# Group 0's context, keys and queries among the experts' blocks, and layer 0's steps in other slots

## The chip, the cores and the metric

One core of a Trainium2 chip. The time is the device time of one execution in microseconds; lower is better. Three executions of the kernel before took 925.92 us in the median (925.82 to 934.65).

## What is computed

Two layers over x and a context, both 32 x 128 x 128 in fp32. `_L0_xattn_ref` is a gated linear attention of 8 heads with a norm per head, `_L0_ffn_ref` a mixture of 8 experts, each token sent to two of them. `_L1_xattn_ref` is softmax attention with 16 heads of 64, `_L1_ffn_ref` a small MLP.

```python
x = x + _L0_xattn_ref(_layernorm(x, axis=-1), ctx_1024, ctx_1024, ...)
x = x + _L0_ffn_ref(_layernorm(x, axis=-1), ...)     # top 2 of 8 experts, relu, weighted sum
x = x + _L1_xattn_ref(_layernorm(x, axis=-1), ctx_1024, ctx_1024, ...)
x = x + _L1_ffn_ref(_layernorm(x, axis=-1), ...)
```

## The kernel before

Work goes in groups of four sequences, 512 tokens each, eight groups. Each engine's program is written out by hand as one loop after another, and semaphores join them.

**Layer 0's attention** runs in iterations t = -2 to 7 of eight slots k. Slot k of iteration t has one half-sequence's work U = 8t + k: TensorE makes scores (L1696) and decay (L1684, L1686), ScalarE its exponential (L795), VectorE the product (`weigh`, L1162), TensorE the outputs (L1707). Around it stand steps of other groups: f = t + 1 gets its gates, p = t - 1 its `head_norm` in four parts, affine and residual (POOL, L561 to L567), q = t - 2 its moments (L1124 to L1128), `rsqrt(1, q)` (POOL, L533 to L539), normalisation (L736), turning (`tokens2`), router `logits` (L1732) and `choose` (L1203 to L1218); r = t - 3 its `rank`, `slots` and the sends. A send (`send`, L574) is one indirect DMA of POOL that scatters 128 tokens into their experts' regions in DRAM (`routed`); eight belong to a group. POOL issues them in its program's order among its other steps.

**The experts** take 23 blocks of 512 rows. Blocks 0 to 7 are the first of each expert; the later ones follow a table, known only when all is routed. SP loads weights (L452, L453) and rows (L456), fills the experts' tails with zeros (L420, two DMAs a block) and stores outputs (L460), all in one queue; at block 8 it waits for the table and all sends. TensorE turns the rows, multiplies up and down in three passes of split fp32r (L1626 to L1628), and turns the output.

**Layer 1** takes steps K of 16 a group, two to a quarter of its score work M. A group's context is turned and split in high and low (L984, L1483), its query too (L736, L993, L1488); sixteen projections J a group (keys and queries by turns of four, evacuated at L969) run eight steps ahead of their scores (L1866). The table `job` gives each result in turn one of two PSUM banks. POOL fetches the experts' outputs for each group (L633), combines them, and scales probabilities (L663).

## Time and profile before

| | us |
|---|---|
| median of the runs | 925.92 |
| profiled execution | 925.26 |
| its span, first to last instruction | 923.4 |
| TensorE busy (matmul) | 836.5 (91%) |
| VectorE, ScalarE, POOL busy | 605.3, 581.7, 457.3 |
| layer 0's weighings, first to last start | 34.9 to 227.3 |
| experts' matmuls | 257.2 to 426.5 |
| first scores of layer 1 | 442.7 |

The page gives one execution. The span is cut into 40 slices of 23 us in which digits give busy tenths. Idle time of an engine costs only where something waits for it, so the stretches between the stages are read with the chain of waits.

### The profile page before, as it was taken

The numbers are of one execution on the slowest core, as the hardware profiler recorded it, in microseconds if no ns is written. First come the engines' busy times: TensorE is split into PE (matmuls) and PEld (weight loads), VectorE is DVE, ScalarE is ACT, GpSimd is POOL, SyncE is SP. The second block draws the span as 40 slices with busy tenths as digits, with TensorE's granted clock in tenths as the row PEclk, the third lists the DMA queues.
The fourth block names the chain that finished last, engine by engine and source line by source line (L and its number), as shares of the span: only waits on it lengthen the run. The fifth ranks groups of instructions, "written<-read, shape, count | busy, mean of one in ns | idle before, by whom it ended". The sixth has DMA issues, their size and how long they took to land.

```text
span 923.4 us, 18833 instructions
## 1 busy us (share of the span) xinstructions
PE 836.5 (91%) x6221; PEld 606.8 (66%) x6221; DVE 605.3 (66%) x1531; ACT 581.7 (63%) x1868; POOL 457.3 (50%) x503
## 2 busy tenths in 40 slices
PE   2699989999369699997899999999999999999996
PEld 1345544544247588885687777777777777777774
DVE  3566877676747575663476767667676676666774
ACT  3566655554337466664666677776867768677664
POOL 3234567655432235572555646366474564743341
PEclk9987775555569899998999999999999999999999
DMA  6201110000246536651100000010100101000000
GB/s 176 102 13 47 38 44 29 21 21 21 89 136 200 149 126 180 175 160 63 30 5 18 5 12 14 4 41 5 32 16 5 38 7 29 19 2 13 1 13 23
DMA packets 51520, 49.03 MB, mean 53 GB/s; under 512 B 8272, under 2 KB 37984, under 8 KB 51424
## 3 DMA queue, kind: packets, MB, share of 16 engines
...
## 4 chain that ended last, share of the span: by engine, by line
PE 57%; DVE 4%; issue 2%; ACT 1%; DMA 1%; SPq 0%; POOL 0%; DVEq 0%
PE bank L1632 10%; PE pair L1866 7%; PE bank L1943 7%; PE bank L1626 7%; PE bank L1957 6%; PE bank L1628 6%; PE bank L1627 6%; DVE fzone L1474 2%; PE bank L1917 2%; PE pair L1626 2%; PE pair L1628 2%; PE pair L1627 2%; PE bank L1925 1%; DMA fzone<-routed 1%; PE bank L1932 1%
## 5 line engine op out<-in xcount | busy, mean ns | idle before, releaser
L977 ACT ACTIVATE fzone<-pair,fzone 128x128 f32<-128x128 f32 x512 | 182.1, 383 | 79.8 <-DVE fzone L1459 79.8
L663 POOL TENSOR_TENSOR fzone<-fzone 128x512 f32<-128x512 f32 x128 | 132.9, 1040 | 148.8 <-DVE fzone L1464 148.2
L1632 PE MATMUL bank<-ident,fzone 128*128 128x128 f32 x884 | 146.8, 292 | 38.9 <-ACT fzone L736 17.6
L1632 PEld LDWEIGHTS bank<-ident,fzone 128*128 128x128 f32 x884 | 108.5, 149 | 78.6 <-ACT fzone L736 20.6
L977 ACT ACTIVATION_READ_ACCUMULATOR fzone<-pair,fzone 128x1 f32 x512 | 114.3, 223 | 0.0
L574 POOL DMA_INDIRECT routed<-fzone,idx x64 | 65.5, 1023 | 94.1 <-issue 82.9
L1469 DVE COPY fzone<-bank 128x512 f32<-128x512 f32 x128 | 88.4, 691 | 27.6 <-PE bank L1632 26.6
L1422 DVE SCALAR_TENSOR_TENSOR rzone<-bank,rzone 128x512 fp32r<-128x512 f32 x92 | 63.4, 691 | 59.7 <-ACT rzone L918 59.1
L1459 DVE TENSOR_REDUCE fzone<-pair 128x4 f32<-128x512 f32 x128 | 82.3, 685 | 19.8 <-PE pair L1866 19.7
L633 POOL DMA_INDIRECT fzone<-yout,gidx x64 | 62.7, 980 | 63.0 <-issue 46.9
L918 ACT ACTIVATE rzone<-bank 128x512 fp32r<-128x512 f32 x92 | 55.0, 597 | 49.6 <-PE bank L1628 49.4
L1162 DVE TENSOR_TENSOR fzone<-pair,fzone 128x512 f32<-128x512 f32 x64 | 44.2, 690 | 60.4 <-ACT fzone L795 41.9
L969 ACT ACTIVATE fzone<-bank 128x512 f32<-128x512 f32 x128 | 77.2, 603 | 9.0 <-PE bank L1628 5.4
L1696 PE MATMUL pair<-fzone 32*128 32x256 f32 x256 | 74.2, 588 | 3.8 <-DVE fzone L1162 3.5
L1866 PE MATMUL pair<-fzone 64*128 64x128 f32 x1024 | 74.4, 285 | 0.7 <-issue 0.7
L1943 PEld LDWEIGHTS bank<-fzone 128*64 128x64 f32 x1024 | 54.6, 137 | 28.1 <-DVE fzone L1474 15.4
L1943 PE MATMUL bank<-fzone 128*64 128x128 f32 x1024 | 70.0, 279 | 1.9 <-issue 0.6
L1016 ACT ACTIVATE fzone<-bank,f_cols 128x512 f32<-128x512 f32 x56 | 43.6, 778 | 43.5 <-PE bank L1917 43.5
L1866 PEld LDWEIGHTS pair<-fzone 64*128 64x128 f32 x1024 | 62.2, 187 | 12.0 <-issue 10.6
L1957 PE MATMUL bank<-wo,fzone 128*128 128x128 f32 x512 | 67.9, 276 | 0.4 <-DVE fzone L1479 0.4
L1479 DVE COPY fzone<-bank 128x512 f32<-128x512 f32 x64 | 43.9, 685 | 31.5 <-PE bank L1943 31.3
L1957 PEld LDWEIGHTS bank<-wo,fzone 128*128 128x128 f32 x512 | 62.2, 192 | 0.8 <-DVE fzone L1479 0.8
...
## 6 DMA issues: line engine op xcount, KB each, us to landing
fzone<-in_L_ffn_w_dram SPq DMA_DIRECT2D x46, 256.0 KB, 3.0
fzone<-routed SPq DMA_DIRECT2D x23, 256.0 KB, 4.0
yout<-fzone SPq DMA_DIRECT2D x23, 256.0 KB, 4.2
routed<-fzone SPq DMA_DIRECT2D x17, 256.0 KB, 3.3
fzone<-in_ctx_dram SPq DMA_DIRECT2D x16, 256.0 KB, 3.2
fzone<-in_x_dram SPq DMA_DIRECT2D x8, 256.0 KB, 3.0
out_dram<-fzone SPq DMA_DIRECT2D x7, 256.0 KB, 2.4
routed<-fzone,idx POOLq DMA_INDIRECT x64, 2.3
```

Of the source, the lines that this page charges most:

```text
L663: gp.tensor_tensor(pr[Q % 4], pr[Q % 4], pm[Q % 4][:, 2, :].unsqueeze(2).to_broadcast([P, HQ, P]), ALU.mult).then_inc(p_ready.sem, 1)
L969: sc.activation(dst[:, J % 4, :], ring("proj", J), ACT.Copy).then_inc(ring_free[bank_of("proj", J)], 1)
L977: last = sc.activation(pr[Q % 4][:, c, :], ABANK[i][:, P * c:P * c + P], ACT.Exp, bias=m[:, 0, c:c + 1], accum_out=m[:, 1, c:c + 1])
L1459: v.reduce_max(pm[(2 * M + i) % 4][:, 0, :], heads4(ABANK[i]), AX, negate=True).then_inc(a_max.sem, 1)
L1469: v.tensor_copy(flat(pts[i]), PTB[:, :]).then_inc(pts_ready.sem, 1)
L1626: pe.matmul(o, lh, rh, start=start, stop=False)
L1627: pe.matmul(o, lh, rl, start=False, stop=False)
L1632: last = pe.transpose(dst[:, P * b:P * b + P], src[:, b, :], ident[:])
L1696: last = pe.matmul(pair[:, i, 0:2 * P], cT[g % 2][part, b, :], qm[g % 2][part, b].rearrange("p h i -> p (h i)"), start=True, stop=True)
L1866: last = pe.matmul(ABANK[i][:, P * c:P * c + P], qt[U % 2][part, c, cols], kt[U % 2][part, c, cols], start=True, stop=True)
L1943: last = pe.matmul(dst[D1 * i:D1 * i + D1, P * c:P * c + P], vv[M % 3][:, 2 * c + i, :], pts[i][:, c, :], start=True, stop=True)
L1957: last = pe.matmul(HACC[:, P * b:P * b + P], ot[M % 2][:, c, :], wo[:, HQ * half + c, :], start=(M % NM == 0 and c == 0), stop=(half == 1 ...
```

## The change

- Group 0's context is loaded ahead of block 8, turned and split in block 7, and its eight keys (`KEYS_0`) are projected there, into the banks TB0 and HB, ahead of block 8's tokens. Its query is normalised in blocks 21 and 22 and turned in block 22. The last block's output is turned within layer 1's first steps.
- Group 1's query and the projections on it come two steps later (`SECOND` = 13), its fetches three steps later, each behind one scaling.
- SP fills tails from block 2 on instead of block 1, and at block 8 issues the weights ahead of the wait for the last sends.
- In layer 0, residual, moments, `rsqrt`, normalisation, tokens, logits, `choose`, rank, slots and sends of a group move ahead by one to nine slots, parts of the head norm by one.

```diff
@@ -303,20 +304,38 @@
 
         RING = [TB0, TB1]
         job = {}
+
+        KEYS_0 = [0, 1, 2, 3, 8, 9, 10, 11]
+        KBANK = [TB0, HB]
+        turn_of = {J: i for i, J in enumerate(KEYS_0 + [J for J in range(NJ) if J not in KEYS_0])}
+
+        SECOND = 13
+
+        def query_step(g):
+            return SECOND if g == 1 else 11
+
+        def projections(K):
+            if SECOND - 1 <= K <= SECOND + 2:
+                return {SECOND + 1: [K + 7, K + 8], SECOND + 2: [K + 8]}.get(K, [])
+            J = K + 2 * AHEAD
+            return [J] if 0 <= J < NJ and J not in KEYS_0 else []
+
         for K in range(-NK, NJ + NK):
             M, g, k = K // 2, K // NK, K % NK
             if K % 2 and 0 <= M < NS:
                 job["val", M] = len(job)
-            if 0 <= K + 2 * AHEAD < NJ:
...
+            if k == 1 and 0 < g + 1 < NG:
                 job["ctx", g + 1] = len(job)
             if k == 7 and 0 <= g - 1 < NG - 1:
                 job["mlp_x", g - 1] = len(job)
             if k == 9 and 0 <= g - 1 < NG - 1:
...
-            if k == 11 and 0 <= g + 1 < NG:
+            if k == query_step(g + 1) and 0 < g + 1 < NG:
                 job["query", g + 1] = len(job)
+            if K == SECOND:
+                job["proj", K + 7] = len(job)
...
@@ -434,10 +459,10 @@
                     sp.wait_ge(x1_ready.sem, x1_ready.at(NG - 1))
                     sp.wait_ge(prefilled, 16 * (E0 + 1))
                 if i == E0:
+                    sp.wait_ge(tails_filled, 16 * E0)
+                    load_ctx(0)
+                    load_ctx(1)
                     sp.wait_ge(table_ready, 1)
...
                     first_rows_sent(i)
+                elif i == E0:
+                    for g in range(NG - 3, NG):
+                        sp.wait_ge(sent[g % 3].sem, sent[g % 3].at(g // 3))
                 sp.dma_start(xs[i % 2], rows.rearrange("o (p c) d -> p (o c) d", p=P)).then_inc(r_in[i % 2].sem, 16)
 
             def store_block(i):
...
                 if i < NB:
                     load_block(i)
-                if 1 <= i <= E0 // 2:
-                    fill_tails(i - 1)
-                if i == E0:
-                    load_ctx(0)
-                    load_ctx(1)
+                if 2 <= i < E0 // 2 + 2:
+                    fill_tails(i - 2)
...
@@ -577,33 +602,31 @@
             for t in range(-2, NG):
                 for k in range(SLOTS):
                     f, n, p, q, r = t + 1, t + 2, t - 1, t - 2, t - 3
+                    if k < SLOTS - 1 and 0 <= r < NG:
+                        send(r, k + 1)
                     if 0 <= q < NG and k == 0:
-                        residual0(q)
-                    if k >= 1 and 0 <= r < NG:
-                        send(r, k - 1)
-                    elif k == 0 and 0 <= r - 1 < NG:
-                        send(r - 1, SLOTS - 1)
+                        rsqrt(1, q)
                     if 0 <= f < NG and k == 1:
                         masked_queries(f)
-                    if 0 <= q < NG and k == 2:
-                        rsqrt(1, q)
                     if t == -1 and k == 3:
                         constants()
-                    if 0 <= n < NG and k == 5:
+                    if 0 <= n < NG and k == 3:
                         rsqrt(0, n)
                     if 0 <= f < NG and k == 6:
                         spread_rows(f)
+                    if 0 <= p < NG and k == 6:
+                        affine(p)
                     if 0 <= p < NG and k == 7:
-                        affine(p)
-
...
+                    if 0 <= q < NG and k == 7:
+                        send(q, 0)
+
+
             rsqrt(1, NG - 2)
-            for k in range(4):
+            for k in range(1, 5):
                 send(NG - 3, k)
             rsqrt(1, NG - 1)
-            for k in range(4, SLOTS):
+            for k in range(5, SLOTS):
...
@@ -696,13 +719,15 @@
             for K in range(-NK, NJ):
                 g, k = K // NK, K % NK
                 f, n = (K + 4) // NK, (K + 4) % NK
+                if f == 0:
+                    n = K + 1 if -1 <= K <= 8 else 12 if K == 10 else -1
                 if k == 4 and 0 <= g - 1 < NG:
                     rsqrt(3, g - 1)
-                if K % 2 == 0 and 1 <= f + 1 < NG:
+                if K % 2 == 0 and 1 < f + 1 < NG:
                     prepare(f + 1, n)
                 if 0 <= K < NJ:
                     scale_probs(K)
-                if K % 2 == 1 and 1 <= f + 1 < NG:
+                if (K % 2 == 1 or f == 0) and 1 <= f + 1 < NG:
...
@@ -848,23 +873,21 @@
                     elif k == 1:
                         if 0 <= f < NG:
                             softplus(f)
-                    elif k == 3:
                         if 0 <= q < NG:
                             normalise1(q)
+                    elif k == 3:
...
+
+            def queries_first(b):
+                act.wait_ge(ln_rstd[2].sem, ln_rstd[2].at(0))
+                last = sc.activation(xg[:, b, :], x2[0][:, b, :], ACT.Identity, bias=nbias[2][:, b:b + 1],
+                                     scale=rstd[2][:, b:b + 1])
+                if b == G - 1:
+                    last.then_inc(xg_ready.sem, 1)
 
 
...
@@ -951,8 +998,17 @@
                 i, c = u // FC, u % FC
                 if c == 0 and i + 1 < NB:
                     weight_high(i + 1)
+                if i == E0 - 1 and c == 0:
+                    context_high(0)
+                if i == E0 - 1 and c == 1:
+                    for J in KEYS_0:
+                        keys_first(J)
                 if c == 1 and i + 1 < NB:
                     tokens_high(i + 1)
+                if FC * (NB - 2) + 2 <= u < FC * (NB - 2) + 2 + G:
+                    queries_first(u - FC * (NB - 2) - 2)
+                if i == NB - 1 and c == 3:
+                    query_high(0)
...
@@ -1349,35 +1397,38 @@
                     if 0 <= U < SLOTS * NG:
                         weigh(U)
                     if k == 0 and 0 <= r < NG:
-                        slots(r)
                         choose(r, 1)
-                    if k == 1 and 0 <= q < NG:
-                        moments1(q)
-                    if k == 2 and 0 <= f < NG:
-                        gate_rows(f, 0)
+                    if k == 1 and 0 <= n < NG:
+                        moments0(n)
+                    if k == 2:
+                        if 0 <= f < NG:
+                            gate_rows(f, 0)
+                        if 0 <= p < NG:
+                            head_norm(p, 0)
                     if k == 3:
                         if 0 <= f < NG:
                             gate_rows(f, 1)
                         if 0 <= p < NG:
-                            head_norm(p, 0)
+                            head_norm(p, 1)
                     if k == 4:
-                        if 0 <= n < NG:
-                            moments0(n)
                         if 0 <= p < NG:
-                            head_norm(p, 1)
+                            head_norm(p, 2)
+                        if 0 <= q < NG:
+                            choose(q, 0)
                     if k == 5:
                         if 0 <= f < NG:
                             joined_rows(f)
                         if 0 <= p < NG:
-                            head_norm(p, 2)
-                    if k == 6 and 0 <= p < NG:
-                        head_norm(p, 3)
-                    if k == 7 and 0 <= q < NG:
-                        choose(q, 0)
+                            head_norm(p, 3)
...
@@ -1712,7 +1765,7 @@
                 pe.wait_ge(oT_ready.sem, oT_ready.at(g, b + 1))
                 pe.wait_ge(hs_ready.sem, hs_ready.at(g, b))
                 if g >= 2:
-                    pe.wait_ge(dve_rank.sem, dve_rank.at(g - 2 if b == G - 1 else g - 3, 1))
+                    pe.wait_ge(dve_rank.sem, dve_rank.at(g - 2 if b >= 2 else g - 3, 1))
                 for i in range(2):
...
@@ -1752,8 +1805,6 @@
                     if 0 <= U - 1 < SLOTS * NG:
                         outputs(U - 1)
                     if k == 0:
-                        if 0 <= r < NG:
-                            rank(r)
                         if 0 <= f < NG:
                             gates(f)
                     elif k == 1:
@@ -1762,15 +1813,18 @@
                     elif k in (3, 5, 7):
                         if 0 <= t < NG:
                             turn_outputs(t, k // 2 - 1)
-                    if k == 4:
+                    if k == 2:
                         if 0 <= q < NG:
                             tokens2(q)
-                    elif k == 5:
+                    elif k == 3:
                         if 0 <= q < NG:
                             logits(q)
+                    elif k == 5:
                         if 0 <= f < NG:
                             turn_floors(f)
                     elif k == 6:
+                        if 0 <= q < NG:
+                            rank(q)
                         if 0 <= n < NG:
...
@@ -1821,25 +1874,55 @@
             def turn_out(i):
                 pe.wait_ge(yT_ready.sem, yT_ready.at(i))
                 pe.wait_ge(yo_ready.sem, yo_ready.at(i - 1))
-                turn(TB1, ysb[i % 2]).then_inc(y_turned.sem, 1)
+                if i == NB - 1:
+                    pe.wait_ge(low_0, 2)
+                turn(rows_bank(i), ysb[i % 2]).then_inc(y_turned.sem, 1)
...
+
+            def key_first(J):
+                i, cols = turn_of[J], slice(P * (4 * (J // 8) + J % 4), P * (4 * (J // 8) + J % 4) + P)
+                if i == 0:
+                    pe.wait_ge(split_low, 3)
+                    pe.wait_ge(low_0, 1)
+                    pe.wait_ge(xsl_ready.sem, xsl_ready.at(E0 - 1))
+                pe.wait_ge(keys_0, max(i - 1, 0))
+                split(KBANK[i % 2], w_hi[1][:, cols], w_lo[1][:, cols], flat(cTh[0]), flat(cTl[0]),
+                      True, True).then_inc(u_done.sem, 1)
+
...
 
             tokens(0)
-            for u in range(FC * NB + FC + 1):
+            for u in range(FC * NB + 3):
                 i, c = u // FC, u % FC
                 if u < FC * NB:
                     up(u)
+                if i == E0 - 1 and c == 0:
+                    context_first()
+                if i == E0 - 1 and c == 1:
+                    for J in KEYS_0:
+                        key_first(J)
+                    pe.wait_ge(keys_0, len(KEYS_0))
                 if c == 1 and i + 1 < NB:
                     tokens(i + 1)
                 if 3 <= u < FC * NB + 3:
                     down(u - 3)
+                if i == NB - 1 and c == 3:
+                    query_first()
                 if c == 0 and i >= 2:
...
@@ -2025,8 +2107,10 @@
                         turn_probs(M - 1, 1)
                     if 0 <= M < NS:
                         values(M)
-                    if 0 <= K + 2 * AHEAD < NJ:
-                        project(K + 2 * AHEAD)
+                    for J in projections(K):
+                        project(J)
+                    if K == -3:
+                        turn_out(NB - 1)
                     if 0 <= u < NG:
                         inner(u, c)
                     if 0 <= g - 1 < NG:
...
                             outer(g - 2)
-                    if 0 <= g + 1 < NG:
+                    if 0 < g + 1 < NG:
                         if k == 1:
                             context(g + 1)
-                        elif k == 11:
+                        elif k == query_step(g + 1):
                             query(g + 1)
+                    if K == SECOND:
+                        project(K + 7)
                     if 0 <= M - 1 < NS:
                         weighted(M - 1)
 
```

How instructions move on the engines. First VectorE in iteration 7 of layer 0 (L1162, in the new program L1210, is the weighing; L1183 and L1184, now L1231 and L1232, are the third part of the head norm; L1209 to L1218, now L1257 to L1266, are `choose`). Before:

```order
L1162 TENSOR_TENSOR fzone<-pair,fzone 128x512
L1183 TENSOR_REDUCE fzone<-fzone 128x32
L1184 TENSOR_SCALAR fzone<-fzone 128x32
L1162 TENSOR_TENSOR fzone<-pair,fzone 128x512
...
L1209 TENSOR_TENSOR fzone<-fzone 128x4
L1211 MAX_INDEX fzone<-fzone 128x8 x4
L1213 CAST fzone<-fzone 128x8
L1214 TENSOR_TENSOR oh<-expert_no,fzone 128x32
L1215 TENSOR_TENSOR oh<-expert_no,fzone 128x32
L1218 TENSOR_TENSOR chosen<-oh 128x32
```

And with the change:

```order
L1210 TENSOR_TENSOR fzone<-pair,fzone 128x512
L1231 TENSOR_REDUCE fzone<-fzone 128x32
L1232 TENSOR_SCALAR fzone<-fzone 128x32
...
L1257 TENSOR_TENSOR fzone<-fzone 128x4
L1259 MAX_INDEX fzone<-fzone 128x8 x4
L1261 CAST fzone<-fzone 128x8
L1262 TENSOR_TENSOR oh<-expert_no,fzone 128x32
L1263 TENSOR_TENSOR oh<-expert_no,fzone 128x32
L1266 TENSOR_TENSOR chosen<-oh 128x32
L1210 TENSOR_TENSOR fzone<-pair,fzone 128x512
```

`choose` stood behind the last weighing of the iteration and now stands in one slot with the third part of the norm. Second, POOL at the end of layer 0 (L567, now L592, is the residual, L574, now L599, the sends, L533 to L539, now L558 to L564, the `rsqrt` of group 6 and then of group 7). Before:

```order
L567 TENSOR_TENSOR x<-fzone 128x512
L574 DMA routed<-fzone,idx 37376x128
L533 TENSOR_TENSOR rstd<-mv,small 128x4
...
L539 TENSOR_TENSOR nbias<-nbias,small 128x4
L574 DMA routed<-fzone,idx 37376x128 x4
L533 TENSOR_TENSOR rstd<-mv,small 128x4
...
L539 TENSOR_TENSOR nbias<-nbias,small 128x4
L574 DMA routed<-fzone,idx 37376x128 x20
```

And with the change:

```order
L592 TENSOR_TENSOR x<-fzone 128x512
L599 DMA routed<-fzone,idx 37376x128
L558 TENSOR_TENSOR rstd<-mv,small 128x4
...
L564 TENSOR_TENSOR nbias<-nbias,small 128x4
L599 DMA routed<-fzone,idx 37376x128 x4
L558 TENSOR_TENSOR rstd<-mv,small 128x4
...
L564 TENSOR_TENSOR nbias<-nbias,small 128x4
L599 DMA routed<-fzone,idx 37376x128 x19
```

The one send behind the residual was the last of group 4 and is now the first of group 5; behind the `rsqrt` of group 7 stand 19 sends instead of 20. Third, TensorE between the last down-projection and the first scores (L1866). Before:

```order
L1628 MATMUL pair<-rzone 128x512
L1632 MATMUL bank<-ident,fzone 128x128 x8
L1626 MATMUL bank<-rzone,wk_h 128x512
L1627 MATMUL bank<-rzone,wk_h 128x512
...
L1628 MATMUL bank<-rzone,wk_l 128x512
L1632 MATMUL bank<-ident,fzone 128x128 x4
L1626 MATMUL bank<-rzone,wq_h 128x512
L1627 MATMUL bank<-rzone,wq_h 128x512
...
L1628 MATMUL bank<-rzone,wq_l 128x512
L1866 MATMUL pair<-fzone 128x128 x8
```

With the change there, first in block 7 (L1685 turns, L1679 to L1681 are the three passes):

```order
L1685 MATMUL bank<-ident,fzone 128x128 x4
L1679 MATMUL bank<-rzone 128x512
L1680 MATMUL bank<-rzone 128x512
L1681 MATMUL bank<-rzone 128x512
L1679 MATMUL bank<-rzone,wk_h 128x512
L1680 MATMUL bank<-rzone,wk_h 128x512
...
L1681 MATMUL bank<-rzone,wk_l 128x512
L1685 MATMUL bank<-ident,fzone 128x128 x4
L1679 MATMUL pair<-rzone 128x512
```

and then at the start of layer 1 (L1949 is scores):

```order
L1681 MATMUL pair<-rzone 128x512
L1679 MATMUL bank<-rzone,wq_h 128x512
L1680 MATMUL bank<-rzone,wq_h 128x512
L1681 MATMUL bank<-rzone,wq_l 128x512
...
L1681 MATMUL bank<-rzone,wq_l 128x512
L1685 MATMUL bank<-ident,fzone 128x128 x4
L1679 MATMUL bank<-rzone,wq_h 128x512
...
L1681 MATMUL bank<-rzone,wq_l 128x512
L1949 MATMUL pair<-fzone 128x128 x8
```

The eight turns and four key projections ahead of the query's turn are gone from the start; eight key projections stand behind the second up-projection of block 7.

## Rows read from the trace of the kernel before

**Rows 1.** The page's part 2: granted clock of TensorE in 40 equal slices, in tenths.

```profile
PEclk9987775555569899998999999999999999999999
```

**Rows 2.** Windows: us, busy (x) of PE, PEld, DVE, ACT, POOL; PEclk, DMA share, GB/s.

```profile
179.00:206.00 27.00, 27.00 (x178) 13.21 (x170) 17.63 (x64) 13.60 (x37) 16.12 (x17) 0.50 0.06 21
256.00:267.00 11.00, 8.87 (x28) 6.59 (x28) 7.12 (x17) 5.04 (x9) 4.22 (x4) 0.71 0.09 31
281.00:305.00 24.00, 23.93 (x117) 18.82 (x116) 18.31 (x37) 17.65 (x33) 5.90 (x6) 1.00 0.69 194
426.50:442.70 16.20, 10.69 (x37) 7.03 (x37) 2.08 (x3) 7.93 (x15) 3.90 (x4) 0.79 0.21 65
```

**Rows 3.** The chain of waits round the first gap: start, us, what.

```profile
310.92 2.61 DMA routed<-fzone,idx
...
316.09 5.41 DMA fzone<-routed
```

**Rows 4.** TensorE's timeline, the first turns of blocks 2 and 8: start, us, idle before.

```profile
272.67 1.12 PE L1632 MATMUL bank<-ident,fzone 128*128 128x128 f32 x4 [6.07 <-DMA fzone<-routed]
...
321.55 1.12 PE L1632 MATMUL bank<-ident,fzone 128*128 128x128 f32 x4 [7.28 <-DMA fzone<-routed]
```

**Rows 5.** POOL's timeline from the end of layer 0: start, us, line, idle before.

```profile
244.84 0.21 POOL L533 TENSOR_TENSOR rstd<-mv,small 128x4 f32<-128x4 f32 x1
...
250.45 0.96 POOL L574 DMA_INDIRECT routed<-fzone,idx  x1 [2.38 <-issue]
...
259.11 0.96 POOL L574 DMA_INDIRECT routed<-fzone,idx  x1 [1.78 <-issue]
...
261.88 0.97 POOL L574 DMA_INDIRECT routed<-fzone,idx  x1 [1.81 <-issue]
```

**Rows 6.** The chain of waits in the second gap.

```profile
434.31 1.64 ACT fzone L736 x4
...
438.71 0.47 PE bank L1626
...
439.88 0.23 PE bank L1627
...
442.73 1.18 PE pair L1866 x16
```

**Rows 7.** The page's parts 5 and 6: a fetch on POOL, and a send's landing.

```profile
L633 POOL DMA_INDIRECT fzone<-yout,gidx x64 | 62.7, 980 | 63.0 <-issue 46.9
...
routed<-fzone,idx POOLq DMA_INDIRECT x64, 2.3
```

**Rows 8.** DMA issues between 281 and 305: count, KB each, median us to landing.

```profile
fzone<-routed SPq DMA_DIRECT2D x4, 256.0 KB, 3.1
...
routed<-fzone,idx POOLq DMA_INDIRECT x6, 3.5
```

**Rows 9.** VectorE's timeline: weighings (L1162) of iteration 6, choose, moments.

```profile
192.13 0.69 DVE L1162 TENSOR_TENSOR fzone<-pair,fzone 128x512 f32<-128x512 f32 x1
...
195.21 0.69 DVE L1162 TENSOR_TENSOR fzone<-pair,fzone 128x512 f32<-128x512 f32 x1 [1.07 <-PE pair L1696]
...
200.06 0.69 DVE L1162 TENSOR_TENSOR fzone<-pair,fzone 128x512 f32<-128x512 f32 x1 [2.83 <-ACT fzone L795]
...
203.11 0.17 DVE L1206 MAX8 fzone<-fzone 128x8 f32<-128x8 f32 x1
...
206.27 0.68 DVE L1162 TENSOR_TENSOR fzone<-pair,fzone 128x512 f32<-128x512 f32 x1
...
243.75 0.28 DVE L1128 BATCH_NORM_AGGREGATE mv<-stats 128x2 f32<-128x6 f32 x3
...
245.65 0.19 DVE L1218 TENSOR_TENSOR chosen<-oh 128x32 bf16<-128x32 f32 x1
```

**Rows 10.** TensorE's timeline in iteration 6: tokens turned, logits.

```profile
192.03 1.12 PE L1632 MATMUL bank<-ident,fzone 128*128 128x128 f32 x4
...
196.15 1.72 PE L1732 MATMUL bank<-fzone 128*128 128x8 f32 x8
```

132 lines of the change are left out of this document (76 added, 56 removed).

## The prediction

> **What bounds the kernel now.** The page's slices come first: for most of slices 3 to 11 TensorE's granted clock is below its higher level [rows 1]. The windows say more. In layer 0's loop TensorE is full (27.00 of 27.00 us) at the clock 0.50, its 1.2 GHz level. From the last down-projection to the first scores it has 10.69 us of work in 16.20 [rows 2].
>
> The chain of waits shows how the first gap ends: the last send leaves POOL at 310.92 and lands 2.61 us later; SP then reads the block table, issues weights, and at 316.09 the rows, which take 5.41 us beside four other transfers; TensorE, which stood there from 314.3, restarts at 321.55 [rows 3, 4]. What is ahead of that is on POOL, one queue: after the `rsqrt` of group 7 (from 244.84) it only sends, 20 times up to 310.92, from 2.7 to 4.5 us apart [rows 5]. So block 8 starts when this train ends, and TensorE's earlier waits in blocks 0 to 7 are no cost of their own.
>
> In the second gap the chain goes from engine to engine: context turned and split, keys, ScalarE's normalisation at 434.31, the query split, TensorE idle 1.50 us until 438.71, scores at 442.73 [rows 6].
>
> **The change, part by part.**
>
> *Transition to attention.* Out of 426.5 to 442.7 go the context's turn and split, four key projections and the query's turn and split: the context and all eight keys of group 0 move into block 7, the query into block 22. What stays is four query projections, each three matmuls of 0.23 us at the higher clock [rows 6], the last output's turn between them, 0.6 us, and the last evacuation: the old stretch waits 0.73 us for it [rows 6]. Sum 4 x 0.70 + 0.6 + 0.8 = 4.2 us against 16.2: **-12**. The query's own chain (four normalisations in 1.64 us, a turn, two evacuations of 0.6 to 0.7) now lies beside block 22's matmuls; if it is late, scores wait for the rest.
>
> *Start of the attention loop.* Keys 8 to 11 leave steps 0 to 3: 4 x 0.70 us of TensorE and four evacuations of ScalarE. The first steps also wait for the softmax's chain, so I take **-2**, between 0 and -2.8. Group 1's query moves from step 11 to 13, and its first projection stands right behind its turn; that chain left TensorE idle for 1.50 us at 438.71 [rows 6]: **+1.5** once. Group 1's fetches wait for the last output's store as before and stand now behind one scaling each. A scaling waits at most for one fetch, 0.98 us [rows 7] and some 2 more if the one before is not through; its user comes a step later: 0.
>
> *Keys in block 7.* Eight splits, 5.6 us, ahead of block 8's tokens, in the old wait. They cost nothing as long as the train ends over 6 us after TensorE gets there; otherwise what sticks out. ScalarE and VectorE evacuate in the same wait.
>
> *The train of sends.* (a) Group 6's residual and moments are now inside the loop, and turning the last heads does not wait for rank and slots of group 5 any more; the moments of group 7 (now 243.75 [rows 9]) come 2.6 us earlier, and 19 sends instead of 20 follow their `rsqrt`. With one interval at the mean of 3.36 (18 from 250.45 to 310.92 [rows 3, 5]) that is -6.0. (b) The other sign. An interval is 2.77 us (259.11 to 261.88) where other transfers are few (share 0.09) [rows 2, 5], and near 3.9 where blocks load (share 0.69; a send lands in 3.5 us there, 2.3 in the median) [rows 2, 7, 8]. Block 2's load stood behind the tails, which wait for a table of block 0; now it does not. TensorE loses a wait of 6.1 us at block 2 [rows 4], and loads run without a break beside the train: of the 15 intervals of groups 6 and 7 about 11 near 3.9 and four near 3, 56 us in all against 51.8 (259.11 to 310.92). With the last two of group 5: **+5**. (c) Block 8's rows are issued as the sends land, without 2.5 us of register loads and weights, and land in about 3.4 us (3.1 beside loads [rows 8], 5.41 before): **-4.3**. Sum **-5.3**: block 8 starts at 316.2. TensorE, which was there at 314.3, is there 8.7 us earlier (6.1 + 2.6), has keys until 311.3 and idles 5 us; I leave its clock there as it was.
>
> Rule against row at (b): beside VectorE busy in 7.12 of 11.00 us the intervals stay at 2.77, and they grow with the other transfers [rows 2, 5]. The Trainium skill (SBUF — State Buffer, Who interferes with whom) has VectorE's two-port copies lock GpSimd out, which stops it writing descriptors. By that rule loads would not matter and (b) would be 0; the trace does not agree, and I sum with +5.
>
> *Layer 0's loop.* The steps of every engine move between the eight slots of an iteration, each slot with one weighing. TensorE must have scores before VectorE weighs them and may not start the next before, so an iteration costs the sum over its slots of the longer engine. Iteration 6 as an example [rows 9, 10]: tokens are turned in slot 2 instead of 4 (1.12 us, 0.9 of it alone): +0.9. Logits are in slot 3 instead of 5 (1.6 us): slot 3 from 3.07 to 4.4, +1.3; slot 5 from 4.85 (195.21 to 200.06) to 3.1, -1.75. Slot 4 (192.13 to 195.21, 3.08) has on VectorE now the weighing 0.6, a part of the head norm 0.9 and all of `choose`, 3.1 us at 203.11, where the weighing at 206.27 follows without idle time, and 1.9 between 243.75 and 245.65: 3.4 to 4.6, +0.9. Slot 7 loses `choose`, -0.5. Sum +0.8 an iteration, in iterations 2 to 7: **+5**. Bounds: -3 if the new pieces ride in idle time; +12 if POOL adds its part. It has eight sends of 2.76 and now spread, affine and residual in one window behind a send, 27 us an iteration where TensorE takes 24 in iteration 3 and 27 to 28.5 later.
>
> Sum: -12 - 2 + 1.5 - 5.3 + 5 = -12.8. From the profiled execution, 925.26 (span 923.4), that is 912.5; the median of the runs is 0.66 above it: **913 us**.
>
> **The rivals.**
> - *The train keeps its pace*: sends would be slow where VectorE is at work, which is as much as before, so (b) is 0: 908. Against it stand the two intervals. By the lock rule of the Trainium skill (SBUF — State Buffer, Who interferes with whom) it would end here.
> - *Layer 0 no longer than now*, by its bound or by more of it at the higher clock: 913 - 5 - 3 = 905. For it, the clock's mean is 0.7 or more up to 138 us; against it, it is 0.5 in every slice from there to 253 us [rows 1].
> - *Gains half lost*: VectorE and POOL stretch the loop by 5 more, or keys and query stick out by 2 to 3 and the loop by half of that: 918 to 921.
> - *Slower.* In slot 1 ScalarE now normalises a group ahead of its next exponential, and needs POOL's `rsqrt`, which needs VectorE's moments in slot 7, which need POOL's residual behind seven sends. If that ring is longer than an iteration, iterations 3 to 7 all wait. The other terms make -17.8, so it decides from 3.6 us each; at 4.5 us: 931. My count is 27 against 28.
> - *The change moves nothing that ends last*: possible for layer 0 and block 7 alone, since the transition's stretch is on the chain: 914.
>
> **The numbers.** Chances: forecast 0.50 (908 to 917), train at its pace 0.10, shorter loop 0.12, half lost 0.22, slower 0.06; the case of nothing moved lies within the forecast's range. 904 to 922 takes in all but the slow case and the outer parts of the shorter loop and the half-lost one, as far as +8 or so on the loop. What can be told from no change here is about 1%. Faster by more (below 916.7): 0.46 of the forecast, 0.22 of the two short cases, 0.02 of the half-lost one, 0.70. Slower 0.05, the rest 0.25.
>
> **What would show it.** Right: no wait of TensorE for rows in block 2; keys in block 7 and 4 to 6 us of idle time behind them; the last send near 315 (310 plus the loop's 5), its intervals near 3.9 in blocks 2 to 6; about 4 us from the last down-projection to scores; 28 us or more an iteration in the second half of layer 0. Wrong: weighings over 30 us an iteration with VectorE waiting for `x` of POOL; scores that wait for the query's split; TensorE waiting in steps 3 to 10 for scaled probabilities.

## The result, and the profile after

| | changed | before, same chips |
|---|---|---|
| median of 20 runs, us | 924.33 (914.15 to 933.12) | 931.58 (921.41 to 936.65) |
| ratio | 0.9929, interval 0.9902 to 0.9957 | |
| profiled execution, its span, us | 918.64, 916.8 | 925.26, 923.4 |

The change makes the kernel 0.7% faster, about half of the 1.4% forecast, and 924.33 lies above the range of 904 to 922. Some 6 us of the absolute miss are the kernel before itself, which took 931.58 on these chips against 925.92 in the three runs shown; the ratio is free of that, and it misses too. Single executions of one kernel differ by 15 to 19 us, so the rest of this section goes by stages of the profiled executions, whose difference (6.6) happens to be that of the ratio.

| stage, us | before | changed | difference | forecast |
|---|---|---|---|---|
| start to first weighing | 34.9 | 31.6 | -3.3 | 0 |
| first to last weighing of layer 0 | 192.4 | 203.2 | +10.8 | +5 |
| last weighing to block 8's rows on TensorE | 94.2 | 87.9 | -6.3 | -5.3 |
| from there to the first scores | 121.2 | 109.8 | -11.4 | -12 |
| first to tenth scores | 58.9 | 62.6 | +3.7 | -0.5 |
| from there to the end | 421.7 | 421.6 | -0.1 | 0 |

In layer 0's loop, a slot runs from one weighing to the next. VectorE's timeline of the changed kernel (start, us, line, shapes, idle before; L1210 is the weighing), iteration 3 and the first weighing of iteration 4:

```profile
100.79 0.69 DVE L1210 TENSOR_TENSOR fzone<-pair,fzone 128x512 f32<-128x512 f32 x1 [1.27 <-PE pair L1749]
104.68 0.69 DVE L1210 TENSOR_TENSOR fzone<-pair,fzone 128x512 f32<-128x512 f32 x1 [2.20 <-ACT fzone L820]
108.07 0.69 DVE L1210 TENSOR_TENSOR fzone<-pair,fzone 128x512 f32<-128x512 f32 x1 [1.50 <-ACT fzone L820]
111.59 0.69 DVE L1210 TENSOR_TENSOR fzone<-pair,fzone 128x512 f32<-128x512 f32 x1
114.18 0.68 DVE L1210 TENSOR_TENSOR fzone<-pair,fzone 128x512 f32<-128x512 f32 x1
117.62 0.68 DVE L1210 TENSOR_TENSOR fzone<-pair,fzone 128x512 f32<-128x512 f32 x1
120.25 0.68 DVE L1210 TENSOR_TENSOR fzone<-pair,fzone 128x512 f32<-128x512 f32 x1
123.39 0.69 DVE L1210 TENSOR_TENSOR fzone<-pair,fzone 128x512 f32<-128x512 f32 x1 [2.46 <-PE pair L1749]
128.16 0.66 DVE L1210 TENSOR_TENSOR fzone<-pair,fzone 128x512 f32<-128x512 f32 x1
```

The same iteration of the kernel before:

```profile
97.81 0.69 DVE L1162 TENSOR_TENSOR fzone<-pair,fzone 128x512 f32<-128x512 f32 x1 [0.25 <-PE pair L1696]
102.46 0.69 DVE L1162 TENSOR_TENSOR fzone<-pair,fzone 128x512 f32<-128x512 f32 x1 [2.37 <-ACT fzone L795]
104.32 0.69 DVE L1162 TENSOR_TENSOR fzone<-pair,fzone 128x512 f32<-128x512 f32 x1
106.03 0.69 DVE L1162 TENSOR_TENSOR fzone<-pair,fzone 128x512 f32<-128x512 f32 x1
109.10 0.69 DVE L1162 TENSOR_TENSOR fzone<-pair,fzone 128x512 f32<-128x512 f32 x1
112.21 0.68 DVE L1162 TENSOR_TENSOR fzone<-pair,fzone 128x512 f32<-128x512 f32 x1
...
117.83 0.69 DVE L1162 TENSOR_TENSOR fzone<-pair,fzone 128x512 f32<-128x512 f32 x1 [1.44 <-PE pair L1696]
122.12 0.68 DVE L1162 TENSOR_TENSOR fzone<-pair,fzone 128x512 f32<-128x512 f32 x1
```

Slot 1 grew from 1.86 us (102.46 to 104.32) to 3.39 and now waits for ScalarE; slot 2 from 1.71 to 3.52 without idle time: VectorE is full. Slot 7 grew from 4.29 us (117.83 to 122.12) to 4.77, and in it VectorE now waits for POOL's residual (L592) before it can take the moments of a group:

```profile
126.95 0.87 DVE L1172 BATCH_NORM_STATS2 stats<-x 128x6 f32<-128x128 f32 x4 [1.17 <-POOL x L592]
```

All of iterations 1 to 6, slot by slot, in us (one execution each; norm_one_slot, norm_back and late_moments_again are runs of the next section):

| slot | 0 | 1 | 2 | 3 | 4 | 5 | 6 | 7 | sum |
|---|---|---|---|---|---|---|---|---|---|
| before | 24.7 | 13.3 | 12.5 | 20.0 | 18.6 | 21.7 | 20.0 | 23.1 | 153.9 |
| changed | 20.4 | 21.6 | 21.5 | 16.0 | 19.7 | 19.1 | 15.8 | 29.5 | 163.7 |
| norm_one_slot | 26.2 | 15.6 | 21.0 | 15.5 | 19.0 | 28.0 | 17.5 | 23.6 | 166.5 |
| norm_back | 21.9 | 21.0 | 12.6 | 22.4 | 20.7 | 14.3 | 21.7 | 30.9 | 165.5 |
| late_moments_again | 26.5 | 15.7 | 12.2 | 19.2 | 15.3 | 22.1 | 18.8 | 27.3 | 157.1 |

In the changed kernel slots 1, 2 and 7 together lose 23.7 us against the kernel before, and the others on balance give 14.0 back.

In iteration 5 (window 157.5 to 186.1) TensorE is no longer full, as it was at the clock 0.50 in the kernel before (28.1 of 28.3 us in its iteration 5, 27.00 of 27.00 in the window of iteration 6 [rows 2]):

```profile
157.50:186.10 28.60, 24.53 (x154) 12.58 (x150) 19.29 (x76) 15.50 (x41) 18.33 (x21) 0.62 0.09 28
```

TensorE works 24.53 of 28.60 us. The clock is higher, and the iteration takes 28.6 us, where it took 28.3 before: what TensorE gained by the clock it waits away.

The first gap, chain of waits of the changed kernel; it answers to [rows 3, 4]. The last send leaves at 317.23:

```profile
319.55 0.24 PE bank L1681
319.82 0.61 ACT fzone L969
320.42 2.31 issue
322.73 1.09 PE bank L1685 x4
```

Keys run on TensorE until 319.8; the rows are issued by SP at 319.70 and used at 322.73, 5.5 us behind the last send's start, where it took 10.6. TensorE idles 2.95 us behind the keys, less than the 4 to 6 forecast, and the last send is later than the forecast 315. The wait for rows in block 2 is gone, as forecast. The second gap, chain of waits, answers to [rows 6]:

```profile
428.33 0.23 PE pair L1681
428.56 0.23 PE bank L1679
...
429.96 0.43 PE bank L1685 x4
...
431.57 0.23 PE bank L1681
431.81 0.73 issue
432.54 1.18 PE pair L1949 x16
```

4.0 us from the last down-projection to the scores. In layer 1, TensorE's timeline of steps 10 to 13:

```profile
467.38 1.16 PE L2039 MATMUL bank<-wo,fzone 128*128 128x128 f32 x8 [0.31 <-DVE fzone L1542]
...
469.27 0.63 PE L1685 MATMUL bank<-ident,fzone 128*128 128x128 f32 x4 [0.73 <-DVE fzone L1532]
...
475.64 0.63 PE L1685 MATMUL bank<-ident,fzone 128*128 128x128 f32 x4 [0.60 <-DVE fzone L1532]
...
478.90 0.47 PE L1679 MATMUL bank<-rzone,wq_h 128*128 128x512 f32 x1 [1.50 <-DVE rzone L1491]
```

The last wait is the forecast 1.50 us. The ones ahead of it come from VectorE, whose moments of group 1 stand until POOL has added x up (L671, from 464.16 to 465.43), with TensorE's copies (L1542, L1532) behind them:

```profile
465.46 0.87 DVE L1172 BATCH_NORM_STATS2 stats<-fzone 128x6 f32<-128x128 f32 x4 [1.85 <-POOL fzone L671]
...
466.67 0.66 DVE L1542 COPY fzone<-bank 128x512 f32<-128x512 f32 x1
```

POOL's first fetch for group 1 shows why x is late. Changed, and then before:

```profile
434.05 1.05 POOL L656 DMA_INDIRECT fzone<-yout,gidx  x1 [13.09 <-DMA yout<-fzone]
```

```profile
431.53 1.05 POOL L633 DMA_INDIRECT fzone<-yout,gidx  x1 [11.63 <-DMA yout<-fzone]
```

It waits for the last output's store. The fetch was 11.2 us ahead of the first scores (442.73) and is 1.5 us behind them now: the scores moved, the store did not.

### The profile page after: what moved, and what is told of

Read it like the earlier page. It is cut to its first block, busy times and chain, and to the rows that moved or that the text cites. A ratio compares the mean times of both kernels' runs of the same rounds, so it can differ in the third digit from the quotient of the medians.

```text
span 916.8 us, 18836 instructions
## 1 busy us (share of the span) xinstructions
PE 834.7 (91%) x6221; PEld 605.5 (66%) x6221; DVE 605.3 (66%) x1531; ACT 582.8 (64%) x1868; POOL 456.4 (50%) x503
## 4 chain that ended last, share of the span: by engine, by line
PE 70%; DVE 9%; issue 9%; POOL 8%; ACT 3%; ACTq 0%; POOLq 0%; DVEq 0%
PE bank L1685 11%; PE bank L1679 8%; PE pair L1949 7%; PE bank L2024 7%; PE bank L1681 7%; PE bank L1680 7%; PE bank L2039 6%; POOL routed L599 3%; PE pair L1681 2%; PE pair L1679 2%; PE pair L1680 2%; DVE fzone L1537 2%; PE bank L1998 2%; PE pair L1749 2%; PE bank L2006 1%
## 5 line engine op out<-in xcount | busy, mean ns | idle before, releaser
L1685 PE MATMUL bank<-ident,fzone 128*128 128x128 f32 x884 | 146.6, 292 | 31.8 <-ACT fzone L761 21.2
L1685 PEld LDWEIGHTS bank<-ident,fzone 128*128 128x128 f32 x884 | 108.5, 148 | 68.8 <-ACT fzone L761 24.2
L599 POOL DMA_INDIRECT routed<-fzone,idx x64 | 64.5, 1008 | 104.2 <-issue 98.4
L1532 DVE COPY fzone<-bank 128x512 f32<-128x512 f32 x128 | 88.4, 691 | 28.2 <-PE bank L1685 27.4
L1522 DVE TENSOR_REDUCE fzone<-pair 128x4 f32<-128x512 f32 x128 | 82.4, 686 | 17.5 <-PE pair L1949 17.4
L1210 DVE TENSOR_TENSOR fzone<-pair,fzone 128x512 f32<-128x512 f32 x64 | 44.0, 688 | 61.2 <-ACT fzone L820 41.0
L1949 PE MATMUL pair<-fzone 64*128 64x128 f32 x1024 | 75.0, 286 | 3.1 <-ACT fzone L1033 2.4
L1749 PE MATMUL pair<-fzone 32*128 32x256 f32 x256 | 70.2, 576 | 6.4 <-DVE fzone L1210 6.1
L1025 ACT ACTIVATE fzone<-bank 128x512 f32<-128x512 f32 x120 | 72.3, 604 | 5.6 <-PE bank L1681 2.7
L1949 PEld LDWEIGHTS pair<-fzone 64*128 64x128 f32 x1024 | 62.7, 188 | 14.4 <-issue 10.6
L1542 DVE COPY fzone<-bank 128x512 f32<-128x512 f32 x64 | 43.9, 686 | 33.1 <-PE bank L2024 32.9
L2039 PEld LDWEIGHTS bank<-wo,fzone 128*128 128x128 f32 x512 | 62.2, 192 | 1.4 <-DVE fzone L1542 1.4
```

The costliest lines, as they stand in the source:

```text
L599: gp.indirect_dma_start(out=routed, out_offset=bass.IndirectOffsetOnAxis(ap=idx[:, g % 3, k:k + 1], axis=0), in_=xh2[g % 3][:, k % G, :], ...
L1532: v.tensor_copy(flat(pts[i]), PTB[:, :]).then_inc(pts_ready.sem, 1)
L1685: last = pe.transpose(dst[:, P * b:P * b + P], src[:, b, :], ident[:])
L1749: last = pe.matmul(pair[:, i, 0:2 * P], cT[g % 2][part, b, :], qm[g % 2][part, b].rearrange("p h i -> p (h i)"), start=True, stop=True)
L1949: last = pe.matmul(ABANK[i][:, P * c:P * c + P], qt[U % 2][part, c, cols], kt[U % 2][part, c, cols], start=True, stop=True)
L2039: last = pe.matmul(HACC[:, P * b:P * b + P], ot[M % 2][:, c, :], wo[:, HQ * half + c, :], start=(M % NM == 0 and c == 0), stop=(half == 1 ...
```

## The experiments

All ratios are against the kernel before on the same chip. Iteration 0 of layer 0 takes 17.4 to 17.8 us in some executions and 23.8 or 24.7 in others, whatever the kernel, so loops are compared without it: 175.0 us before, 185.5 changed. Every row shows one profiled execution, and one kernel's executions differ: changed and changed_again are the same program, and their loops differ by 4.6 us, their ways to the last send by 2.8; rest_alone has the old slots of the kernel before, and its loop is 5.1 us longer. What holds in spite of that is the whole: the seven runs with the old order (early_gates' two steps or not) and the kernel before take 175.0 to 180.1 us, the changed kernel, changed_again, l0_alone and late_first_query 185.5 to 190.1, without overlap; the means are 10 us apart. Columns: loop without iteration 0; last weighing to last send; last weighing to block 8's rows; from there to first scores; first to tenth scores.

| run | loop | last send | rows | scores | ten scores | ratio (interval) |
|---|---|---|---|---|---|---|
| before | 175.0 | 83.6 | 94.2 | 121.2 | 58.9 | |
| changed | 185.5 | 82.4 | 87.9 | 109.8 | 62.6 | 0.9929 |
| l0_alone | 185.7 | 79.0 | 89.0 | 119.8 | 58.9 | 1.0028 (0.9988, 1.0068) |
| rest_alone | 180.1 | 87.1 | 92.6 | 109.8 | 61.4 | 0.9856 (0.9805, 0.9907) |
| early_gates | 175.2 | 87.3 | 92.9 | 108.8 | 61.0 | 0.9861 (0.9800, 0.9923) |
| late_first_query | 186.1 | 85.5 | 91.0 | 108.4 | 61.8 | 0.9891 (0.9853, 0.9929) |
| late_moments | 178.0 | 85.1 | 90.5 | 108.6 | 59.9 | 0.9879 (0.9832, 0.9925) |
| keys_in_loop | 175.5 | 84.7 | 90.1 | 109.1 | 62.1 | 0.9888 (0.9832, 0.9944) |
| old_loads | 175.0 | 85.9 | 104.6 | 107.5 | 64.0 | 0.9986 (0.9953, 1.0019) |
| old_tails | 176.9 | 83.2 | 95.5 | 107.1 | 62.5 | 0.9923 (0.9887, 0.9958) |
| norm_one_slot | 187.8 | 86.3 | 91.7 | 108.9 | 61.6 | none given; median 930.38 of four |
| norm_back | 187.9 | 83.3 | 88.8 | 108.8 | 63.2 | 0.9940 (0.9902, 0.9978) |
| normalise_behind | 200.9 | 81.3 | 86.7 | 107.8 | 63.1 | one run, 936.62 |
| changed_again | 190.1 | 79.6 | 85.9 | 107.1 | 62.2 | 0.9933 (0.9895, 0.9970) |
| late_moments_again | 180.0 | 85.0 | 90.7 | 111.2 | 59.9 | 0.9826 (0.9769, 0.9882) |

**The change in two halves.** l0_alone has only the new slots of layer 0, rest_alone everything else. early_gates adds to the latter:

```diff
-                    if 0 <= n < NG and k == 5:
+                    if 0 <= n < NG and k == 3:
                         rsqrt(0, n)
...
+                    if k == 1 and 0 <= n < NG:
+                        moments0(n)
...
                     if k == 4:
-                        if 0 <= n < NG:
-                            moments0(n)
```

l0_alone: 

> The kernel before with only layer 0's steps in their new slots; transition, query steps and SP's order stay as before. Theory A (the new slots lengthen the loop by 10.8 us, against 3.3 us from the earlier start and some 2 us behind the last weighing, so that the first rows come 5.5 to 6 us later and one send fewer gives 3 back): the loop takes 203 us from first to last weighing (192.4 before), block 8 starts 2 to 4 us later than before, profiled 927 to 929. Rival B (the longer loop of the changed kernel comes from something else in it): loop 192 to 195 us and 918 to 921. Rival C (the prediction's sum for layer 0 by itself, loop +5 and train -6): 924.

rest_alone: 

> The changed kernel with layer 0's steps back in their old slots: transition, query steps and SP's order are the new ones. Theory A: the loop takes 192.4 us again and starts at 34.9; block 8 starts between 319 and 322; from there to the first scores 110 us, from there to the end 484 us as in the changed kernel: profiled 915 to 918. Rival (layer 0's new slots were worth it): 921 or more.

early_gates: 

> As rest_alone, and of layer 0's changes one alone: the first norm's moments of group t + 2 in slot 1 instead of 4, its rsqrt on POOL in slot 3 instead of 5. Theory A (the earlier start of the loop, 31.6 instead of 34.9, comes from these two steps and nothing else): first weighing at 31.6, loop 192 to 194 us, everything behind it 2 to 3.3 us earlier than in rest_alone, profiled 912 to 915. Rival (the start comes from other steps): first weighing at 34.9 and no gain.

By itself the new order of layer 0 gives nothing (1.0028), and the rest by itself gives 1.4% (0.9856), more than the whole change did (0.9929), though the intervals of these two still overlap (one ends at 0.9907, the other begins at 0.9902); side by side, at the end of this section, they do not. l0_alone came out at 925.28, below the 927 to 929 expected: the loop is 203.46 us as theory A says, but the way to the last send is 4.6 us shorter than before, more than the one send I had reckoned. rest_alone's profiled execution had an iteration 0 of 23.8 us and a span of 924.0, so only its stages and its ratio are used; its rows stood at 331, not 319 to 322, by that, by a loop 5.1 us and by a train 3.5 us longer than before. early_gates shows the two early steps alone start the loop 3.3 to 3.7 us sooner (31.2 against 34.9) at no cost to it.

**Which part of the new slots makes the loop longer.** norm_one_slot is early_gates with

```diff
                             gate_rows(f, 0)
+                        if 0 <= p < NG:
+                            head_norm(p, 0)
...
-                            head_norm(p, 0)
+                            head_norm(p, 1)
...
-                            head_norm(p, 1)
+                            head_norm(p, 2)
...
-                            head_norm(p, 2)
-                    if k == 6 and 0 <= p < NG:
-                        head_norm(p, 3)
+                            head_norm(p, 3)
```

and ScalarE's `squares` and `head_rstd` in slots 3 and 4 instead of 4 and 5.

> early_gates, with only the four parts of the head norm (VectorE) and its squares and roots (ScalarE) one slot earlier, as in the changed kernel. Theory A (slot 2 went from 1.7 to 3.5 us since VectorE has the first part of the norm beside the gate rows there, and slot 6, that lost its part, has TensorE's work to do anyway): the loop is 4 to 8 us longer than 192.7. Rival B (the loop grew by normalisation and tokens in slots 1 and 2, or by choose): within 1.5 us of 192.7.

norm_back is the changed kernel with these lines the other way round, and `affine(p)` in slot 7; it also has group 1's moments in step 10 of layer 1, as late_moments below, which does not touch layer 0:

> The changed kernel with two things altered: the four parts of layer 0's head norm, its squares and roots back in their old slots (POOL's affine goes to slot 7, right ahead of the residual), everything else of layer 0 in the new slots; and group 1's moments in step 10 of layer 1. Theory A (the head norm's place alone made the loop longer): slot 2 is back at 1.7 us or 2.5 at the lower clock, loop 193 to 198 us instead of 203, the train still 4 us shorter behind the last weighing than in the kernel before (82 or less from there to the last send), block 8 starts at 311 to 317, profiled 904 to 911. Rival (VectorE waits for POOL's residual in slot 7, and the new slots cost what the norm cost): loop 201 or more, profiled 914 or more.

The norm alone one slot earlier costs 12.6 us between these two executions (175.2 to 187.8), more than the 4 to 8 expected; against the longest loop in the old order, 180.1, it is still 7.7. VectorE's timeline of norm_one_slot, slots 2 to 5 of iteration 3:

```profile
117.63 0.66 DVE L1211 TENSOR_TENSOR fzone<-pair,fzone 128x512 f32<-128x512 f32 x1
121.11 0.69 DVE L1211 TENSOR_TENSOR fzone<-pair,fzone 128x512 f32<-128x512 f32 x1
123.70 0.68 DVE L1211 TENSOR_TENSOR fzone<-pair,fzone 128x512 f32<-128x512 f32 x1
126.95 0.69 DVE L1211 TENSOR_TENSOR fzone<-pair,fzone 128x512 f32<-128x512 f32 x1 [1.57 <-ACT fzone L822]
131.62 0.69 DVE L1211 TENSOR_TENSOR fzone<-pair,fzone 128x512 f32<-128x512 f32 x1 [1.95 <-ACT fzone L822]
```

and of early_gates:

```profile
102.49 0.66 DVE L1211 TENSOR_TENSOR fzone<-pair,fzone 128x512 f32<-128x512 f32 x1
104.17 0.69 DVE L1211 TENSOR_TENSOR fzone<-pair,fzone 128x512 f32<-128x512 f32 x1
107.23 0.69 DVE L1211 TENSOR_TENSOR fzone<-pair,fzone 128x512 f32<-128x512 f32 x1
109.59 0.69 DVE L1211 TENSOR_TENSOR fzone<-pair,fzone 128x512 f32<-128x512 f32 x1 [0.35 <-PE pair L1749]
114.44 0.69 DVE L1211 TENSOR_TENSOR fzone<-pair,fzone 128x512 f32<-128x512 f32 x1 [2.82 <-ACT fzone L822]
```

Slot 2 takes 3.48 instead of 1.68 us, slot 4 3.25 instead of 2.36; slot 3 gives 0.5 back. So far theory A holds, but norm_back refutes that it is the norm alone: with the norm in its old slots slot 2 is 1.7 to 2.9 us, and slots 3, 4 and 7 take 4.3, 3.7 and 4.8 in iteration 3, for the loop 187.9. Either half of the new order costs about what both cost together.

The table of slots tells the two causes apart. Slot 2 is long in the two kernels with the norm's first part in it (21.5 and 21.0 us) and short in the others (12.2 to 12.6). Slots 1 and 7 are long in the two that have everything else moved: 21.6 and 21.0 in slot 1, 29.5 and 30.9 in slot 7, against 13.3 to 15.7 and 23.1 to 27.3 in the others. In slot 1 VectorE is not full: it waits for ScalarE, which normalises a group ahead of the exponential (the 1.50 us at 108.07). In slot 7 `slots` and the moments came in for `choose`, and VectorE waits for POOL's residual four times in the changed kernel (4.5 us), five times in norm_back (6.8 us) and never in the kernel before, as norm_back's rival says. Why slots 3 and 6, which give 4 us each back in the changed kernel, give none in norm_back was not taken apart. No packing tried with the new order was as short as the old one.

**ScalarE's order in slot 1.** The changed kernel with `normalise1(q)` behind `values0(f)`, behind the exponential:

> The changed kernel with ScalarE's normalisation of group t - 2 behind the next exponential in slot 1 instead of ahead of it. If the 1.64 us ahead of the exponential were what made slot 1 3.4 us long instead of 1.9, slot 1 goes to 2 us, and TensorE waits for the tokens in slot 2 instead: loop 198 to 204. Rival (it is the clock and the head's last part): slot 1 stays above 3 us.

Both expectations missed. Slot 1 fell to 2.9 us, but slot 2 went to 5.04 (TensorE waits there for the tokens, its next scores behind them) and slot 3 to 4.27: 15.4 us more than in the changed kernel's first execution, 10.8 more than in changed_again. This one execution had the clock 0.50 in all of iterations 2 to 6 (0.62 to 0.69 in the changed kernel), so part of the 15.4 may be the clock. As far as one run tells, the normalisation ahead of the exponential is the smaller evil.

**SP's order.** old_loads is early_gates with

```diff
-                if 2 <= i < E0 // 2 + 2:
-                    fill_tails(i - 2)
+                if 1 <= i <= E0 // 2:
+                    fill_tails(i - 1)
...
                     sp.wait_ge(table_ready, 1)
+                    for g in range(NG - 3, NG):
+                        sp.wait_ge(sent[g % 3].sem, sent[g % 3].at(g // 3))
...
-                elif i == E0:
-                    for g in range(NG - 3, NG): ...
                 sp.dma_start(xs[i % 2], ...
```

> early_gates, with SP's order of before: tails from block 1 on, and block 8's weights behind the wait for the last sends. Theory A (the prediction's (b) and (c)): TensorE waits 6 us for block 2's rows again, the train of sends ends 2 to 4 us earlier, block 8's rows are issued 2.5 us behind the last landing and take 5.4 instead of 3: block 8 starts 1 to 3 us later than in early_gates. Rival (the wait in block 2 was a cost): 5 us later or more.

old_tails has only the first of the two hunks:

> early_gates, with the tails filled from block 1 on as before, and the weights of block 8 still ahead of the wait for the last sends. Theory A (old_loads lost because block 8's weights came late and ScalarE's split of them stood ahead of the context's; the tails have nothing to do with it): TensorE waits 6 us in block 2, keys run in block 7 as in early_gates and end 6 us later, at 316 to 317, block 8's rows are turned at 316 to 318, profiled 908 to 911. Rival (the wait in block 2 costs): block 8's rows 3 us later or more, 911 to 915.

old_loads missed by far: block 8's rows come 11.7 us later, not 1 to 3. ScalarE's timeline there:

```profile
309.93 0.60 ACT L944 ACTIVATE rzone<-bank 128x512 fp32r<-128x512 f32 x1
317.53 0.63 ACT L931 ACTIVATE rzone<-fzone 128x512 fp32r<-128x512 f32 x1 [7.01 <-DMA fzone<-in_L_ffn_w_dram]
318.07 0.58 ACT L960 ACTIVATE rzone<-bank 128x512 fp32r<-128x512 f32 x1
```

ScalarE splits block 8's weights (L931) and then the context (L960). With the weights behind the last send, the context waits for them, and all eight keys run after the wait instead of in it. They also run slower: TensorE had idled 7.31 us, the granted clock fell, and the keys' matmuls take 0.63 us each up to 324.3 and 0.40 from there on. With only the tails back (old_tails) the weights are in time; TensorE waits 5.95 us in block 2, its keys end that much later, and they stick out: rows 2.6 us later than in early_gates, though the last send leaves 4.2 us sooner. The result falls between theory and rival; it suggests that the tails' move costs the train and pays by bringing TensorE to the keys in time, though 2.6 us is no more than what two executions of one program differed by.

**Layer 1.** late_first_query is the changed kernel with

```diff
-                return {SECOND + 1: [K + 7, K + 8], SECOND + 2: [K + 8]}.get(K, [])
+                return {SECOND + 1: [K + 6, K + 7], SECOND + 2: [K + 7, K + 8]}.get(K, [])
```

and the three `if K == SECOND` pieces taken out. 

> The changed kernel, with the first query projection of group 1 in step 14 instead of behind the query's turn in step 13. Theory A (the 1.50 us in which TensorE waits behind that turn is a cost by itself): the wait at 478.9 goes, from first scores to the end 1.0 to 1.8 us less, profiled 917. Rival (these steps are bound by the softmax's chain, and the wait moves to the next turn of probabilities): the same within 0.4 us.

late_moments is early_gates with `moments2(1)` at the end of step 10's work on VectorE instead of in step 9. 

> early_gates, with VectorE's moments of group 1 at the end of step 10 of layer 1 instead of in step 9. Theory A (half of the 3 us that steps 10 to 17 lost comes from VectorE standing in front of these moments until group 1's x is added up, with copies for TensorE queued behind it): the waits of 0.67 and 0.72 us of TensorE in steps 10 and 11 go, first scores to the end 482.5 to 481.1 us, the 1.50 us behind the query's turn stay. Rival (the copies are late by themselves): no change within 0.3 us.

keys_in_loop is early_gates with `KEYS_0 = [0, 1, 2, 3]`. 

> early_gates, with keys 8 to 11 of group 0 back in steps 0 to 3 of layer 1 and only four keys in block 7. Theory A (each key costs its three matmuls where it stands, and in block 7 they hide in the wait for the last sends): block 8 starts at the same time, first scores to the third ones 12.1 us as in the kernel before instead of 10.6, so 1.5 us slower. Rival (the first steps wait for the softmax's chain anyway): 10.6 us still, no difference.

The 1.50 us wait went in late_first_query, and 1.1 us was won. Seventh to tenth scores, the stretch that holds the wait, take 21.62 us there and 22.72 to 22.75 in the twelve other executions with the query in step 13, the changed one among them (20.17 before). That is theory A's 1.0 to 1.8, and its rival falls. First scores to the end are 483.2 us against 484.2 and 484.8 in the two executions of the changed kernel, though its steps 10 and 11 fell in a stretch at the clock 0.83 and took 10.08 us. late_moments took its two waits away: sixth to seventh scores 7.09 us instead of 8.18, first scores to the end 481.6 instead of 482.5, and 481.5 when repeated. keys_in_loop: first to third scores 12.08 us against 10.60, as theory A says, so these four keys in block 7 are worth 1.5 us, not the 2.8 of their matmuls.

**Side by side.** 

> The changed kernel itself, beside the next one on the same chip. Theory A: 0.993 of the kernel before; loop of layer 0 without its first iteration 185 to 187 us; first scores to the end 482 to 484.

> late_moments once more. Theory A (layer 0's new slots take back 5 to 7 us of what the rest of the change gains): 0.985 to 0.988 of the kernel before, so 5 to 7 us under the changed kernel; loop of layer 0 without its first iteration 175 to 180 us. Rival (the difference between the two lies in the chips they ran on): within 2 us of the changed kernel.

0.9933 and 0.9826 on one chip: medians 924.76 and 914.37. The loops differ by 10.1 us. Both expectations were missed in part: changed_again's loop is 190.1 instead of 185 to 187 and its first scores to the end take 484.8 instead of 482 to 484 (its ratio is as expected), and late_moments_again is 10.4 us under it instead of 5 to 7, so the rival of the chips falls. The version with the old slots, early gates and late moments beats both the changed kernel and the one before, by 1.1% and 1.7%; the intervals of the two ratios (0.9895 to 0.9970, 0.9769 to 0.9882) do not overlap.

## Why the prediction came out wrong

The forecast was -12.8 and the profiled execution gave -6.6. Of the 6.2 us between them the loop makes +5.8, the first steps of attention +4.2, the start -3.3, the train -1.0, the transition +0.6. That the sum is off by no more is in part luck: a start that was not in the sum pays most of what attention lost.

- *Layer 0's loop* is the step that failed: +5 in the sum, +10.8 measured (+10.5 without iteration 0; +15.1 in changed_again), near the bound of +12. The method, the longer engine in each slot, was applied to iteration 6 alone and with pieces missing. Forecast and measured there: slot 1 nothing, +0.5; slot 2 +0.9, +1.0; slot 3 +1.3, -0.5; slot 4 +0.9, +0.4; slot 5 -1.75, -2.2; slot 7 -0.5, +1.5; the whole +0.8, -0.4 (27.3 to 26.9). In slot 2 the number is right by luck: it was counted for the tokens on TensorE, and what fills the slot is VectorE with the head norm's first part, which was not in the sum. Slot 7 was credited with the loss of `choose`, and `slots` and the moments that take its place were left out. The ScalarE work ahead of slot 1's exponential stood in a rival only. Over iterations 1 to 6 slots 1, 2 and 7 lost 8.3, 9.0 and 6.4 us.
- Against the kernel before the loss shows in iterations 1 to 3 (+1.7, +4.3, +3.1). Against early_gates, with the old slots for all but two steps and the same 175 us, it is +3.3, +1.6, +0.6, +2.2, +3.2, -1.5 in iterations 1 to 6, so where it shows goes with where the higher clock falls in an execution. Slot 2 is 1.71 us in the old order at the higher clock and 2.57 at the lower, and 3.5 to 3.7 in the new one at either: the same piece costs 1.8 us in the one and 1.0 in the other. That the higher clock is why the loss shows in some iterations, and why iteration 6 shows none, is argued from this and not tested.
- *The start* was not costed: earlier moments and `rsqrt` bring the first weighing 3.3 us forward. early_gates shows that these two steps suffice.
- *The train of sends* was right in sum (-6.3 for -5.3). Its parts: (a) -4.6 for -6.0 (l0_alone), (b) between +1.5 and +4.2 for +5 (early_gates against old_loads and old_tails), (c) -5.1 for -4.3. The parts are no surer than the 2.8 us between two executions of one program. The working of (b) also has a slip: 11 intervals at 3.9 and four at 3 are 54.9 us and not 56, which would have made it +4. By the Trainium skill's lock rule (SBUF — State Buffer, Who interferes with whom) (b) would be nothing; the trace does not agree. Its best row is the interval of the kernel before that starts at 267.4: 3.9 us long with VectorE idle all through it and a DMA share of 0.77, where the one at 253.2 took 2.75 with VectorE busy for 2.49 of 2.70 us and a share of 0.08. The trace does not tell whether any of that work was two-port copies; the row without VectorE needs no such knowledge. Columns as in [rows 2]:

```profile
253.20:255.90 2.70, 1.23 (x9) 0.86 (x9) 2.49 (x18) 0.21 (x2) 0.95 (x1) 0.50 0.08 24
267.38:271.29 3.91, 0.00 (x0) 0.00 (x0) 0.00 (x0) 0.00 (x0) 0.97 (x1) 0.74 0.77 242
```

- *SP's move of the weights* I priced as 2.5 us of issues. old_loads and old_tails, which differ in it alone, have block 8's rows 9.1 us apart, since it carries the keys as well: the context's split stands behind the weights' on ScalarE. Some 2 of the 9.1 are the lower clock at which the first keys then ran. In the changed kernel this comes out right, but for a reason that the prediction did not see.
- *The transition* was right: 4.0 us from the last down-projection to the scores against 16.2, -12.2 for -12 (the stage in the table, -11.4, has 15 blocks of the experts ahead of it).
- *The start of attention* was -2 and is -1.5 by early_gates; in the changed kernel's profiled execution it is +0.5, since TensorE's clock was 0.57 from 437 to 445. That is no property of the change: changed_again has 10.6 us from first to third scores, where the profiled one has 12.5. Nor does it last: TensorE waits for group 1's x in step 10 anyway, and sixth to seventh scores take 7.8 us in the first and 9.3 in the second.
- *Group 1's query* was +1.5 and is +3.2, +4.8 in changed_again, from third to tenth scores. The wait of 1.50 us is there to the hundredth, and late_first_query prices it at 1.1 us. Sixth to seventh scores, 7.15 us before, take 7.8 and 9.3, and 7.09 in late_moments: this part is VectorE behind moments that need group 1's x. The rest, 1.5 of the 2.6 us that seventh to tenth scores lost, was not taken apart. I had written that the fetches wait for the last store "as before" and cost nothing. They do wait as before, and that is the cost: with scores 10 us earlier the slack of 11.2 us is gone.
- Of the rivals "gains half lost" came true, with its first mechanism: the loop 5.8 us over the sum, with VectorE and also ScalarE in it. The "slower" rival's ring from slot 7 to slot 1 did not stretch every iteration (4 to 6 took 29.3, 28.6 and 26.9 us, the 30 us named as its sign was not reached), but its waits are in the trace. VectorE waited for POOL's `x`, which was named as a sign of being wrong, and in iteration 5 ScalarE stood 2.51 us for POOL's `rsqrt` ahead of the exponential, in a slot 1 of 5.65 us (2.91 before):

```profile
163.34 1.65 ACT L761 ACTIVATE fzone<-x,nbias,rstd 128x128 f32<-128x128 f32 x4 [2.51 <-POOL nbias L564]
```
